# Mixer phase: own-token term on ScalarE and GpSimd, experts summed on the vector engines, stages reordered

**Profile.** How to read it: one execution, slowest core, us unless ns; L and a number is a source line. 1 busy time by engine, 2 the same in 40 slices (tenths; PEclk the granted TensorE clock), 3 DMA queues, 4 the chain that set the end, 5 groups by cost and what they waited for, 6 DMA issues and landing times. The chain is left out here.

```text
span 2890.3 us, 41583 instructions
## 1 busy us (share of the span) xinstructions
PE 2428.1 (84%) x14724; PEld 1163.0 (40%) x14724; DVE 1918.0 (66%) x4634; ACT 1465.3 (51%) x2794; POOL 1257.4 (44%) x1104
## 2 busy tenths in 40 slices
PE   2788988898889889988898837999999999997578
PEld 1223332332333233323332224666666666665333
DVE  4776777677777777777777213666666666665477
ACT  2266656655665666566655625555555555552000
POOL 3365556555655655565553412233223223322233
PEclk8799999999999999999999968999999999998789
DMA  2212111111121112111111010000000000000011
GB/s 101 64 32 47 39 36 36 46 34 41 30 52 34 27 44 49 31 31 47 44 27 26 5 45 5 8 12 12 8 9 12 9 11 8 9 5 9 26 51 44
DMA packets 73293, 87.01 MB, mean 30 GB/s; under 512 B 9216, under 2 KB 59520, under 8 KB 72960
## 3 DMA queue, kind: packets, MB, share of 16 engines
q1 hardware_dynamic: 73088, 84.37, 11.6%
HBM read 21.16 MB, written 12.58 MB: 12 GB/s over the span
## 5 line engine op out<-in xcount | busy, mean ns | idle before, releaser
L327 DVE TENSOR_REDUCE mS<-ps 128x1 f32<-128x512 f32 x1024 | 676.2, 680 | 319.4 <-PE ps L670 314.9
L464 ACT ACTIVATE pr<-ps 128x512 f32<-128x512 f32 x1024 | 583.5, 596 | 394.6 <-PE ps L654 383.5
L533 POOL TENSOR_TENSOR prs<-pr 128x512 f32<-128x512 f32 x384 | 484.3, 1277 | 336.5 <-ACT pr L464 336.5
L670 PE MATMUL ps<-kst,qst 96*128 96x512 f16 x1024 | 406.7, 398 | 60.7 <-DVE mS L327 48.3
L654 PE MATMUL ps<-qst,kst 97*128 97x512 f16 x1024 | 400.6, 395 | 47.9 <-ACT pr L464 45.5
L692 PE MATMUL ps<-pr,vt 128*32 128x512 f32 x2048 | 286.1, 632 | 0.1
L654 PEld LDWEIGHTS ps<-qst,kst 97*128 97x128 f16 x1024 | 99.5, 98 | 412.6 <-ACT pr L464 275.2
L537 POOL TENSOR_TENSOR terms<-terms 128x512 f32<-128x512 f32 x128 | 162.2, 1267 | 138.6 <-DVE terms L320 138.6
L320 DVE TENSOR_TENSOR terms<-ps,rope 128x512 f32<-128x512 f32 x256 | 172.5, 676 | 28.0 <-POOL lo L542 22.0
L1396 ACT ACTIVATE m_rl<-m_ps,posb 128x512 f32<-128x512 f32 x128 | 86.1, 684 | 192.2 <-PE m_ps L1682 192.2
L670 PEld LDWEIGHTS ps<-kst,qst 96*128 96x128 f16 x1024 | 101.5, 99 | 197.6 <-DVE mS L327 129.1
(11 more groups left out here) (250 smaller groups left out, 4489.9 us busy)
## 6 DMA issues: line engine op xcount, KB each, us to landing
qst<-hi SPq DMA_DIRECT2D x128, 128.0 KB, 2.4
kst<-hi SPq DMA_DIRECT2D x128, 128.0 KB, 2.4
qst<-lo SPq DMA_DIRECT2D x64, 128.0 KB, 2.4
kst<-lo SPq DMA_DIRECT2D x64, 128.0 KB, 2.4
x<-in_q SPq DMA_DIRECT2D x16, 256.0 KB, 2.7
rope<-in_rope SPq DMA_DIRECT2D x1, 4096.0 KB, 12.2
x<-yold SPq DMA_DIRECT2D x16, 256.0 KB, 2.3
m_x<-x SPq DMA_DIRECT2D x16, 256.0 KB, 2.8
```

Source lines behind the costliest of these rows:

```text
L327: v.tensor_reduce(mS[:, b % 2, t, s:s + 1], ps[:, 2 + n % 2, :], AX, ALU.max).then_inc(S["s_read"], 1)
L464: a.activation(pr[:, s % 2, g, :], ps[:, g % 2, :], ACT.Exp, scale=ATT_SCALE).then_inc(S["exp"], 1)
L533: g.tensor_tensor(prs[:, c, :], pr[:, 0, c, :], pr[:, 1, c, :], ALU.add).then_inc(S["prs"], 1)
L670: mm(ps[:, 2 + n % 2, :], qst[0:3 * DH, h, P * t:P * t + P], kst[0:3 * DH, h, :], start=True, stop=True).then_inc(S["s"], 1)
```

**Old kernel.**

- median of 3 runs: 2895.76 us (2888.0 to 2897.27)
- the profiled execution, its time: 2892.05 us
- its span: 2890.3 us
- TensorE busy (matmul): 2428.1 us, 84%
- VectorE busy: 1918.0 us, 66%
- ScalarE busy: 1465.3 us, 51%
- GpSimd busy: 1257.4 us, 44%
- granted TensorE clock, mean: 0.938 of full speed

**Task.**

```python
# layer 4: experts; counts is how often each of the 8 experts is chosen, over all tokens
expert_out = relu(einsum('bsd,ehd->bseh', x, expert_w) + expert_b)
x = x + 0.5 * einsum('bseh,e->bsh', expert_out, counts) / total
# layer 5: mixer, 32 heads of 8 columns, R = 2, state 64, chunks of 128 tokens
...
y_intra = einsum('bclmgr,bclmge,bcmgerp->bclgep', sg, dg, xgc) + einsum('bclmgr,bclmge,bcmgerp->bclgep', sb, dg, xbc)
y_inter = SCALE * einsum('bclgn,bclge,bcgenp->bclgep', Cc, dec_in, Sprev)
y = (y_intra + y_inter).reshape(B, T, D_INNER)
y = _rms(y * silu(z))
x = x + y @ W_out
```

**Patch.**

- Own-token term: ScalarE scales the token's own inputs by the two per-token numbers `gd`, GpSimd adds the two results and scales them per head. TensorE's diagonal products and ScalarE's diagonal matrices are gone.
- Output of a chunk: VectorE scales two parts instead of three and adds them, GpSimd adds the own-token part, and TensorE turns the sum by one plain transpose per half instead of three accumulating products.
- Experts: those with even numbers go to VectorE, which keeps a running sum (it uses max(p, -b) + b = ReLU(p + b)); those with odd numbers stay on ScalarE, and GpSimd sums them. VectorE adds both halves, and TensorE turns the sum by four transposes instead of 32 products with the identity.
- `MIXER_AT` gets other slots, 41 instead of 30. TensorE's mean-square products come ahead of the turn within a slot.

```diff
 MIXER_AT = {
-    "wo": 1, "out": 2, "stats_gate": 2, "xn_gate": 4, "turn_gate": 5, "gate": 6, "top": 8,
-    "variants": (0, 5, 12, 19), "chunks": (2, 7, 14, 21), "states": (2, 7, 14, 21), "chunks_rest": (3, 8, 15, 22),
-    "products": (4, 9, 16, 23),
-    "turn_y": (7, 11, 18, 25), "gated": (8, 12, 19, 26), "squares": (8, 12, 19, 26), "mean": (10, 14, 21, 28),
-    "mean_read": 29,
-    "stats": 0, "xn": 2, "turn": 4, "experts": (7, 8, 9, 11, 12, 13, 15, 16), "sum": (9, 10, 11, 13, 14, 15, 17, 18),
-    "y": 19, "stats2": 20, "xn2": 23, "turn2": 26,
-    "project": (0, 1, 3, 4), "gates": 5, "shift": 6, "soft": 7, "steps": 8, "norm_bc": 8, "sums": 10,
-    "angles": 13, "weights": 15, "rotate": 17, "diagonal": 20, "diagonal_p": 18, "diagonal_a": 21, "bt": 21,
-    "scores": 24, "mask": 26,
+    "wo": 1, "out": 1, "stats_gate": 2, "xn_gate": 5, "turn_gate": 6, "gate": 7, "top": 8, "variants": (0, 5, 11, 12),
+    "chunks": (2, 7, 16, 20), "states": (2, 6, 14, 19), "chunks_rest": (5, 9, 19, 22), "products": (5, 9, 18, 28),
+    "own": (0, 1, 13, 19), "own_p": (1, 5, 11, 25), "whole": (5, 8, 18, 39), "turn_y": (7, 10, 19, 27),
+    "gated": (7, 11, 18, 35), "squares": (9, 13, 25, 28), "mean": (10, 15, 25, 33), "mean_read": 40, "stats": 0,
+    "xn": 2, "turn": 3, "experts": (6, 7, 9, 10, 12, 13, 15, 17), "summed": 18, "sumT": 20, "y": 21, "stats2": 27,
+    "xn2": 27, "turn2": 31, "project": (0, 1, 2, 5), "gates": 6, "shift": 5, "soft": 6, "steps": 8, "norm_bc": 6,
+    "sums": 9, "angles": 13, "weights": 14, "rotate": 18, "diagonal": 27, "diagonal_p": 18, "bt": 20, "scores": 23,
+    "mask": 34,
 }
...
# VectorE
+                def expert(b, e):
+                    n = e // 2
+                    dve.wait_ge(S["ex"], upto("ex", b, e + 1))
+                    if n == 0:
+                        ins = v.tensor_scalar(acc[:, 0, :], ps[:, 0, :], ew["negb"][:, 0:1], ew["sumb"][:, 0:1],
+                                              ALU.max, ALU.add)
+                    else:
+                        dve.wait_ge(S["ex_v"], upto("ex_v", b, n))
+                        ins = v.scalar_tensor_tensor(acc[:, n % 2, :], ps[:, 0, :], ew["negb"][:, e:e + 1],
+                                                     acc[:, (n - 1) % 2, :], ALU.max, ALU.add)
+                    ins.then_inc(S["ex_v"], 1)
+                def sum_experts(b):
...
+                    v.tensor_tensor(acc[:, 0, :], acc[:, 1, :], rl[:, 0, :], ALU.add).then_inc(S["summed"], 1)
...
                     v.tensor_tensor(
                         pt[:, t % 2].rearrange("p c (h q) -> p c h q", q=HP),
-                        ps[:, 6:8, :].rearrange("p b n -> p (b n)")[:, 128:896].rearrange("p (c h q) -> p c h q", c=3, q=HP),
-                        dec[:, b % 2, 3:6, t, :].rearrange("p c (h o) -> p c h o", o=1).to_broadcast(
-                            [P, 3, M_HEADS, HP]), ALU.mult).then_inc(S["prod"], 1)
+                        ps[:, 6:8, :].rearrange("p b n -> p (b n)")[:, 128:640].rearrange("p (c h q) -> p c h q", c=2, q=HP),
+                        dec[:, b % 2, 3:5, t, :].rearrange("p c (h o) -> p c h o", o=1).to_broadcast(
+                            [P, 2, M_HEADS, HP]), ALU.mult).then_inc(S["prod"], 1)
+                    dve.wait_ge(S["prod"], upto("prod", b, t + 1))
+                    v.tensor_tensor(pt[:, t % 2, 0], pt[:, t % 2, 0], pt[:, t % 2, 1], ALU.add).then_inc(S["pair"], 1)
...
# ScalarE
-                def diagonals(b):
-                    act.wait_ge(S["gd"], all_of("gd", b))
-                    for t in range(NT):
-                        for r in range(R):
-                            ins = a.activation(dg[:, b % 2, t, r, :], w["ident"][:, :], ACT.Copy, scale=gd[:, t, r:r + 1])
-                    ins.then_inc(S["dg"], 1)
+                def own_token(b, t):
...
+                    for r in range(R):
+                        ins = a.activation(own[:, t % 2, r].rearrange("p (h q) -> p h q", q=HP), xr[:, b % 2, t, :, r, :],
+                                           ACT.Copy, scale=gd[:, b % 2, t, r:r + 1])
+                    ins.then_inc(S["own"], 1)
...
# GpSimd
+                def add_experts(b, n):
+                    pool.wait_ge(S["relu"], upto("relu", b, n + 1))
+                    g.tensor_tensor(rl[:, n - 1, :], rl[:, n - 1, :], rl[:, n, :], ALU.add).then_inc(S["added"], 1)
+                    if n == 3:
+                        pool.wait_ge(S["added"], upto("added", b, 2))
+                        g.tensor_tensor(rl[:, 0, :], rl[:, 0, :], rl[:, 2, :], ALU.add).then_inc(S["added"], 1)
+                def own_term(b, t):
...
+                    wait(g.tensor_tensor(own[:, t % 2, 0], own[:, t % 2, 0], own[:, t % 2, 1], ALU.add))
+                    wait(g.tensor_tensor(own[:, t % 2, 0].rearrange("p (h q) -> p h q", q=HP),
+                                         own[:, t % 2, 0].rearrange("p (h q) -> p h q", q=HP),
+                                         dec[:, b % 2, 5, t, :].rearrange("p (h o) -> p h o", o=1).to_broadcast(
+                                             [P, M_HEADS, HP]), ALU.mult))
+                def whole_output(b, t):
+                    pool.wait_ge(S["pair"], upto("pair", b, t + 1))
+                    g.tensor_tensor(pt[:, t % 2, 0], pt[:, t % 2, 0], own[:, t % 2, 0], ALU.add).then_inc(S["y_sum"], 1)
...
# TensorE
-                    for r in range(R):
-                        mm(ps[:, 7, 128:384], dg[:, par, t, r, :], xr[:, par, t, :, r, :],
-                           start=r == 0, stop=r == R - 1, skip_group_check=True)
...
                 def turn_y(b, t):
-                    pe.wait_ge(S["prod"], upto("prod", b, t + 1))
+                    pe.wait_ge(S["y_sum"], upto("y_sum", b, t + 1))
...
                     for c in range(2):
-                        for k in range(3):
-                            ins = mm(ps[:, 5, P * c:P * c + P], pt[:, t % 2, k, P * c:P * c + P], w["ident"][:, :],
-                                     start=k == 0, stop=k == 2, skip_group_check=True)
+                        ins = nc.tensor.transpose(ps[:, 5, P * c:P * c + P], pt[:, t % 2, 0, P * c:P * c + P],
+                                                  w["ident"][:, :])
...
-                def sum_expert(b, e):
-                    pe.wait_ge(S["relu"], upto("relu", b, e + 1))
-                    for t in range(NT):
-                        ins = mm(ps[:, 2, P * t:P * t + P], rl[:, e % 4, P * t:P * t + P], w["ident"][:, :],
-                                 start=e == 0 and t == 0, stop=e == EXPERTS - 1, skip_group_check=True)
-                    ins.then_inc(S["added"], 1)
...
+                            if q == AT["sumT"]:
+                                pe.wait_ge(S["summed"], all_of("summed", ffn))
+                                for t in range(NT):
+                                    ins = nc.tensor.transpose(ps[:, 2, P * t:P * t + P], acc[:, 0, P * t:P * t + P],
+                                                              w["ident"][:, :])
+                                ins.then_inc(S["sumT"], 1)
```

More of the change, by code:

```diff
@@ L973, in _ @@
                 v.tensor_reduce(ew["sumb_all"][:, :], ew["posb"][:, :], AX, ALU.add)
+                v.tensor_reduce(ew["sumb"][:, :], ew["posb"][:, 0:EXPERTS:2], AX, ALU.add)
                 wait(v.tensor_scalar(ew["negb"][:, :], ew["posb"][:, :], -1.0, None, ALU.mult))
@@ L1014, in mixer_phase @@
         xn, xnT = sb("xn", [P, 3, NT, D]), sb("xnT", [P, 3, SEQ])
-        rl = sb("rl", [P, 4, SEQ])
+        acc, rl = sb("acc", [P, 2, SEQ]), sb("rl", [P, EXPERTS // 2, SEQ])
         xr, zsT = sb("xr", [P, 2, NT, M_HEADS, R, HP]), sb("zsT", [P, 2, 2, SEQ])
@@ L1037, in mixer_phase @@
         bt = sb("bt", [P, 2, NT, 2, P])
-        gs, dg = (sb(n, [P, 2, NT, R, P]) for n in ("gs", "dg"))
-        gdp, gd = sb("gdp", [P, NT, R, N_STATE]), sb("gd", [P, NT, R])
+        gs = sb("gs", [P, 2, NT, R, P])
+        gdp, gd = sb("gdp", [P, NT, R, N_STATE]), sb("gd", [P, 2, NT, R])
         zero, ones = sb("zero", [P, P]), sb("ones", [P, 2])
@@ L1042, in mixer_phase @@
         state, kept = sb("state", [P, 4, P]), sb("kept", [P, P])
-        pt = sb("pt", [P, 2, 3, D_INNER])
+        pt, own = sb("pt", [P, 2, 2, D_INNER]), sb("own", [P, 2, R, D_INNER])
         yzT, sqy = sb("yzT", [P, NT, 2, P]), sb("sqy", [P, 2, 2, P])
@@ L1055, in mixer_phase @@
         PER = {"var": 2, "shift": 2, "xn": 2, "xT": 2, "xnT": 2, "ex": EXPERTS,
-               "relu": EXPERTS, "added": EXPERTS, "y": 1, "var2": 1, "shift2": 1, "xn2": 1, "xT2": 1, "xnT2": 1,
+               "relu": EXPERTS // 2, "ex_v": EXPERTS // 2, "added": EXPERTS // 2 - 1, "summed": 1, "sumT": 1, "y": 1, "var2": 1, "shift2": 1, "xn2": 1, "xT2": 1, "xnT2": 1,
                "gate": 1, "gate_read": 1, "wo": 1, "y2": 1,
                "pr_x": NT, "pr_b": NT, "pr_z": 2, "ev_x": NT, "ev_b": NT, "ev_z": 2, "sq": 1, "u": 1, "act": 1,
```

(84 more changed lines are left out.)

**Forecast.** The bound was to pass from TensorE to VectorE, 85% busy, cutting the period by 8.6 us to 48.5 us. Over 16 batches that is 138 us: 2896 - 138 is about 2758, stated as 2755 us, range 2690 to 2830.

**Effect.** The edit saved 3.0% of the run time.

The changed kernel takes 2806.2 us (2800.53 to 2807.72, 4 runs) against 2892.53 us (2888.0 to 2897.27) for the kernel before: 86 us or 3.0% less by the medians; the ratio of the runs is 0.9695, 95% interval 0.9676 to 0.9713. The profiled execution took 2806.0 us, its span is 2804.2 us.

The account below looks back on a forecast made before the run.

Parts of the forecast that it names:

- A batch takes 57.1 us and TensorE sets the pace before the change: Mixer phase before the change: seven batches in a 400 us stretch, 57.1 us each, with TensorE busy 92%.
- TensorE falls from 52.6 to 34.5 us per batch: Mixer phase: expert sums, three-way turns and diagonal products go, 20.0 us per batch; twelve plain transposes return, costing 1.9 us.
- VectorE rises to 41 us, GpSimd to 29, ScalarE stays near 29: Mixer phase, per batch: VectorE gains 4 us, GpSimd gains some 12 us, ScalarE loses expert passes and diagonals, gains short copies.
- The period becomes 48.5 us because VectorE becomes the bound and can be 85% busy: Mixer phase: VectorE can't be full because preparing a batch is one chain over all engines; period 8.6 us less.
- The strongest way to a slower kernel: Mixer phase: engines wait for each other in program order, period grows to 59 us, giving 2925 us; slower 0.06.

**Why the prediction was right on the side and short on the size.**

The forecast was 2755 us with 2690 to 2830; measured were 2806.2 us, 86 less than before. The main cause of the gain is that TensorE, the busiest engine, lost work: cut out of the old kernel with nothing moved, that work was worth 81 us. The new order of the stages is what lets the moved work keep that gain: in the old order the same kernel takes 2995 us. Point by point:

- *A batch takes 57.1 us and TensorE sets the pace before the change.* Right in the main: TensorE was busy 92% of the time, and with only its work cut, 15 us per batch, the kernel took 2810 us, 81 less than before. But the period fell by 4.8 us for those 15: TensorE's idle time rose from 4.8 to 10.7 us per batch, and its granted clock fell from 0.97 to 0.92 (2000 to 2400 us). The 57.1 us came from counting whole batches in a 400 us stretch; the settled distance between batches was 58.1.
- *TensorE falls from 52.6 to 34.5 us per batch.* It fell only to 40.3. The transposes had been priced at 155 ns each, from dense ones; in the changed kernel the eight for the output come to 264 ns each (16.9 us for 64) and the four for the expert sum to 279 ns (6.7 for 24), 3.2 us per batch instead of 1.9. The larger part is in products that the change didn't touch: they take 37.1 us per batch (2000 to 2400 us) where they took 32.8. About 10 us of each period, 6.87 of them busy, run at a granted clock of 0.52, which, as an estimate (half of those 6.87 us), accounts for some 3 us of that.
- *VectorE rises to 41 us, GpSimd to 29, ScalarE stays near 29.* Measured 41.2, 31.1 and 28.8 us. For VectorE two misses cancelled, which is luck: the pieces that it gained, less what it saved, come to 5.1 us instead of 4, as the expert sum took 1443 ns and not 700, and a comparison that the change didn't touch (L65, twice per batch) fell from 843 to 188 ns.
- *The period becomes 48.5 us because VectorE becomes the bound and can be 85% busy.* This is the step that missed. VectorE is 80% busy and the period 51.5 us, so a batch gains 6.2 us, not 8.6: 92 us instead of 138. VectorE's load alone doesn't set the period: with 1.9 us less of it per batch the kernel still took 2797 us. Nor does the step through GpSimd alone: taken off the way, it left 2798 us, though VectorE got 1.2 us busier by it. Both together left 2794 us, with VectorE 0.9 us less busy. The period was always 51.4 to 51.5 us, and its settled value 51.20, while the granted clock went from 0.90 to 0.87, that is, from about 20 to 26% of the time at 1.2 GHz (worked out from the mean). With 5.4 us of useless TensorE work per batch added to that last kernel it took 2773 us at a granted clock of 0.93. So a part of what is saved elsewhere may come back as a slower TensorE. It isn't isolated: the added work also took 0.7 us per batch off one VectorE instruction, and 3.9 us of such work in the changed kernel raised the clock from 0.90 to 0.95 and left the period where it was. What sets the 51.2 us stays open.
- *What was left out: the slots.* The sum treated the new order as neutral. It isn't, on either side:

| | old slots | new slots |
|---|---|---|
| old work | 2892 us | 2938 us |
| work moved | 2995 us | 2806 us |

 The moved work in the old slots is 103 us slower than the kernel before, the old work in the new slots 48 us slower; only together they gain 86. The gain is TensorE's relief; the slots are what keeps the extra trips between engines from costing more than it. With the work moved TensorE was idle 20 us per batch in the old slots and 11 in the new ones. Each of the two mixed kernels has some stages in slots picked for it, and other picks weren't tried, so 2995 and 2938 us are each one order's time.
- *The strongest way to a slower kernel: engines waiting for each other in program order, a period of 59 us, 2925 us.* That is what the moved work does in the old slots, only more: 64.4 us and 2995 us. The mechanism was named rightly, and it was the slots that kept it away, which the forecast had no row for.

The Trainium skill, page "TensorE: Matmul & The Clock Gate", section "HAM oscillation — how this bites in real kernels", tells of kernels whose waits between bursts of matmuls put the clock down again in every turn of the loop. This trace agrees: once per period TensorE is busy 2.95 of 6.7 us, and the granted clock is 0.52 in the 10.2 us after that, though what TensorE waits for here are other engines.

**What to carry to other kernels.**

Taking work from the busiest engine shows its worth only down to the next chain of waits. Cut it out first with nothing put in its place, which tells what the relief is worth in the old order (here 81 us, 4.8 us per batch for 15 us of TensorE work). Treat the order of the stages as part of the move, since the same work was 103 us slower or 86 us faster by its slots alone. Measure a relief before judging by it: of 2.3 us meant to be saved on VectorE, 0.9 were left once GpSimd's work had shifted beside it. Where TensorE stops being the bound, read the granted clock stretch by stretch, but don't count the slow stretch as lost time until a run shows it: here a clock of 0.95 instead of 0.90 left the period as it was. When several reliefs in different places all leave the period where it is, suspect something that moves with them.

**What the runs showed of the hardware.**

- The granted clock fell in every period after a thin stretch of TensorE work, and fell further when VectorE had less to do: 0.90 in the changed kernel, 0.87 with less VectorE work, 0.95 with 3.9 us of useless products per batch, which cost no time (2791 us against 2806).
- The settled distance between batches was 51.20 us, as a mean over whole rounds, in five kernels: the changed one, the one with those 3.9 us added, the one with 1.9 us less on VectorE, the one with a GpSimd step off the way, and the one with the last two together. No run shows why.
- VectorE and GpSimd slow each other where VectorE reads two tiles from SBUF and GpSimd reads there too. VectorE's expert sum of 512 columns (L1133) took 1444 ns as a rule and 693 at its shortest. GpSimd's 512-column additions (L1502, two per batch) took 1268 and 2586 ns in one batch, the longer one begun while VectorE ran L1211. VectorE's expert passes (L1126), with one input in PSUM and one in SBUF, stayed within 739 to 753 ns:

```profile
L1126 DVE SCALAR_TENSOR_TENSOR m_acc<-m_ps,negb,m_acc x48: 739/745/753, 1722.8 to 2494.0; 128x512 f32<-128x512 f32 x48
...
L1133 DVE TENSOR_TENSOR m_acc<-m_acc,m_rl x16: 693/1444/1458, 1731.1 to 2498.9; 128x512 f32<-128x512 f32 x16
```

```profile
L1502 POOL TENSOR_TENSOR m_rl<-m_rl x32: 1261/1269/2590, 1724.6 to 2494.3; 128x512 f32<-128x512 f32 x32
```

 The Trainium skill, page "SBUF — State Buffer", section "Who interferes with whom", says that a VectorE instruction with two SBUF inputs contends with a GpSimd instruction that reads SBUF, and that one with at most one SBUF input, outside VectorE's two-port modes, doesn't. These rows agree.
- The attention phase, the same in all kernels here, ended between 1691.8 and 1705.4 us. A difference of some 10 us between two of these kernels can't be put down to the mixer phase by the total time alone.
